# Turning the sign of the attention scores so that one fused instruction yields the negated row maximum

## The chip, the cores and the metric

The program runs on all 8 cores of one Trainium2 chip. Each core computes everything that the whole image needs and keeps an eighth of the query rows as its own. The metric is the device time of the slowest core in microseconds (us). The kernel before takes 246.48 us, the median of three runs (246.01 to 246.5).

## The reference

Sixteen images of 256 x 256 pass through three steps. A three-level Haar transform weighs its bands with a learnt softmax and is turned back into an image `h`. Then causal attention with 16 heads of 16 features is added to `h`, and at last a gated recurrence. The part that matters here is the attention on a layer-normed image, each image being 256 tokens of 256 features:

```python
score = jnp.einsum('bhnd,bhmd->bhnm', q, k) * scale
causal = jnp.tril(jnp.ones((S, S), dtype=bool))
score = jnp.where(causal, score, -jnp.inf)
attn = jax.nn.softmax(score, axis=-1)
```

## The kernel before, in words

The kernel is a software pipeline over images, written out by hand: every engine has its own program, and semaphores carry each dependence. Step `s` of the pipeline attends to image `s`, makes keys and values for image `s + 1`, prepares the features of image `s + 2` and finishes image `s - 1`. Within a step each engine's instructions stand in a fixed order, so an instruction that waits holds up all that follows it on that engine and nothing on the others. The order on TensorE is made by `pe_program`; VectorE (DVE), ScalarE (ACT) and GpSimd (POOL) loop over the same steps.

An image's scores are two blocks `m = 0, 1` in PSUM, one for each half of the heads, 128 rows (heads x own queries) by 384 columns: 128 columns for the queries of the first half of the image and 256 for those of the second half. The chain of one image runs over four engines:

- `spread_q` (L927, DVE) copies the queries into a block-diagonal `q_diag`, multiplying by the constant `head_mask`, which holds the factor `DH ** -0.5` for the features of each head and 0 elsewhere.
- `job_s` (L1339 and L1340, PE) multiplies `q_diag` with the keys into `scores`.
- `row_maxima` (L968 and L972, DVE) waits for a block's scores (`s_full`). For the 128 and the 256 columns it issues a `tensor_tensor_reduce` that adds the constant `causal` (0 or -1e30) in place and takes the row maximum into `row_max`. In the trace that is a custom instruction and a read of its accumulator. Then it waits on its own engine for that read (`max_step`) and multiplies the two maxima by -1 into `neg_max` (L972), which releases `max_ready`.
- `exps` (L627, ACT) waits for `max_ready` and computes `exp(score + neg_max)` and the row's sum, two activations a block.
- `invert_sums` (L978, DVE) and `normalise` (L635, ACT) divide by the sum; PE turns the probabilities (L1347), ACT copies them (L600), PE multiplies with the values (L1360, L1361), and DVE takes the result (L951, L957).

Behind `row_maxima` on DVE stand, in most steps, `take_xt_lo` (L983, the low part of the next features, for which PE's keys wait), `take_means`, `take_attention`, `invert_sums` and `image_dots` (L834, small products with their accumulator reads). In the last two steps `take_small` (L1028, the gates) follows it instead. DMA issues stand on the queues of SP and ACT at the start and of SP alone later, and none of them stands in or next to the lines above.

Of the kernel before, what the change touches and what calls it, by code (L numbers as in the profile page):

```python
# [10 lines left out]
ALU = mybir.AluOpType  # L11
ACT = mybir.ActivationFunctionType
# [3 lines left out]
P = 128  # L16
# [6 lines left out]
DH = D // HEADS  # L23
EPS = 1e-5
MASKED = -1e30
LOWEST = -3e38
ROOT_HALF = 0.5 ** 0.5

# [2 lines left out]
HPT = HEADS // KT  # L32
# [171 lines left out]
def build(nc, x, maps, a_map, consts, qkv, ffn, rest, tok_b, col_b, bo, out):  # L204
    ctx = ExitStack()
    with ctx:
        def sb(name, shape, dt=F32):
            return ctx.enter_context(nc.sbuf_tensor(name, shape, dt))

        def ps(name, shape):  # L210
            return ctx.enter_context(nc.psum_tensor(name, shape, F32))

        def sem(name):
            return ctx.enter_context(nc.semaphore(name))
# [4 lines left out]
        def constant(name):  # L219
            first, count = CONST_AT[name]  # L220
            return const[:, first:first + count]
# [3 lines left out]
        causal, pick, dot_norm = constant("causal"), constant("pick"), constant("dot_norm")  # L225
        head_mask, low16, high16 = constant("head_mask"), constant("low16"), constant("high16")
# [49 lines left out]
        v = sb("v", [P, V_RING, TILES, D])  # L276
        probs = sb("probs", [P, 2, KT, SC_W])
        probs_t = sb("probs_t", [P, KT, SC_W])
        row_max = sb("row_max", [P, 4])
        neg_max = sb("neg_max", [P, 4])  # L280
        row_sum = sb("row_sum", [P, 4])
        row_inv_sum = sb("row_inv_sum", [P, 4])
# [25 lines left out]
        scores = ps("scores", [P, KT, 512])  # L308
# [24 lines left out]
        own_in = [sem("own_in_even"), sem("own_in_odd")]  # L333
        xt_hi_ready, eps_added = sem("xt_hi_ready"), sem("eps_added")
        q_ready = sem("q_ready")
        s_full, max_step, max_ready, exp_done, inv_ready, probs_ready = (sem(k) for k in (
            "s_full", "max_step", "max_ready", "exp_done", "inv_ready", "probs_ready"))
        low_ready = sem("low_ready")
        own_step, h_ready, bn_done, mv_done, eps_done, rstd2_done, shift2_done, xn2_ready = (sem(k) for k in (
            "own_step", "h_ready", "bn_done", "mv_done", "eps_done", "rstd2_done", "shift2_done", "xn2_ready"))  # L340
# [201 lines left out]
        def _(act):  # L542
# [79 lines left out]
            def exps(n, m):  # L622

                act.wait_ge(max_ready, 2 * n + m + 1)
                for part, (first, end) in enumerate(((0, P), (P, SC_W))):
                    j = 2 * m + part
                    act.activation(probs[:, n % 2, m, first:end], scores[:, m, first:end], ACT.Exp,  # L627
                                   bias=neg_max[:, j:j + 1], accum_out=row_sum[:, j:j + 1]).then_inc(exp_done, 1)

            def normalise(n, m):  # L630
# [60 lines left out]
            def drain(s, to_add, to_gate):  # L691

                if attends(s):
                    normalise(s - 1, 0)
                    normalise(s - 1, 1)
                if to_gate is not None:
                    take_xt2(to_gate)
                if attends(s):
                    exps(s, 0)
                    exps(s, 1)  # L700
                if to_add is not None:
                    apply_ln2(to_add)
                if attends(s):
                    gate_tanh(scan_at(s, 0))
                if attends(s - 1):
                    take_probs_t(s - 1)
                if attends(s):
                    normalise(s, 0)
                    normalise(s, 1)
                if to_gate is not None and s < LAST_SCANS_FROM:  # L710
                    take_gates(to_gate)
                if s >= LAST_SCANS_FROM:
                    last_gate_tanh(scan_at(s, 0))
                elif not attends(s):
                    gate_tanh(scan_at(s, 0))
# [17 lines left out]
            for s in range(FIRST_STEP, LAST_STEP + 1):  # L733
# [27 lines left out]
                if attends(s):  # L761
                    exps(s, 0)
                    exps(s, 1)
# [20 lines left out]
        def _(dve):  # L784
# [177 lines left out]
            def row_maxima(n):  # L962

                for m in range(KT):
                    dve.wait_ge(s_full, 2 * n + m + 1)
                    for part, (first, end) in enumerate(((0, P), (P, SC_W))):
                        at = scores[:, m, first:end]
                        last = dve.tensor_tensor_reduce(at, at, causal[:, first:end], 1.0, LOWEST, ALU.add, ALU.max,  # L968
                                                        row_max[:, 2 * m + part:2 * m + part + 1])
                    last.then_inc(max_step, 1)  # L970
                    dve.wait_ge(max_step, 2 * n + m + 1)
                    dve.tensor_scalar(neg_max[:, 2 * m:2 * m + 2], row_max[:, 2 * m:2 * m + 2], -1.0, None, ALU.mult)\  # L972
                        .then_inc(max_ready, 1)

            def invert_sums(n):
                for m in range(KT):
# [113 lines left out]
            def drain(s):  # L1090

                to_add, to_gate = group_ending(BACK_GROUPS, s - 2), group_ending(BACK_GROUPS, s - 3)
                if to_add is not None:
                    add_attention(to_add)
                if s >= LAST_SCANS_FROM:
                    if to_gate is not None:
                        take_last_gates(to_gate)
                    next_state(scan_at(s, 0))
                    if to_gate is not None:
                        keep_x(to_gate)  # L1100
                    return
                if attends(s):
                    row_maxima(s)
                take_small(s, 0)
                if attends(s):
                    invert_sums(s)
                    next_state(scan_at(s, 0))
                elif attends(s - 1):
                    keep_x(group_ending(BACK_GROUPS, s - 4))
                if attends(s - 1):  # L1110
                    take_attention(s - 1)
                if not attends(s):
                    next_state(scan_at(s, 0))
# [305 lines left out]
def haar_matrix(n):  # L1419

    sums, rows, norms = np.eye(n), [], []
    for level in (1, 2, 3):
        rows.append(sums[0::2] - sums[1::2])
        sums = sums[0::2] + sums[1::2]
        norms.append(np.full(len(sums), 2.0 ** (-level / 2)))
    return np.concatenate(rows + [sums]), np.concatenate(norms + [norms[-1]])
# [14 lines left out]
def core_constants(core):  # L1441
    rows, norm = haar_matrix(P)
    cols, col_norm = haar_matrix(D)
    p = np.arange(P)
    token = p ^ core
    parts = {"row_fwd": rows.T, "row_inv": (rows * (norm ** 2)[:, None])[:, token], "ident": np.eye(P)}
    for name, first in (("map_rows1", 64), ("map_rows2", 96)):
        turn = np.eye(P)
        n = P - first
        sums, made, scale = np.eye(n), [], 1.0  # L1450
        for _ in range({64: 2, 96: 1}[first]):
            scale *= ROOT_HALF
            made.append((sums[0::2] - sums[1::2]) * scale)
            sums = sums[0::2] + sums[1::2]
        turn[first:, first:] = np.concatenate(made + [sums * scale])
        parts[name] = turn.T
    query = CORES * (p % OWN_T) + core
    diag = np.where(token[None, :] <= query[:, None], 0.0, MASKED)
    parts["causal"] = np.concatenate([diag, np.zeros((P, P)), diag], axis=1)
    level = np.where(p < 64, 1, np.where(p < 96, 2, np.where(p < 112, 3, 4)))  # L1460
    pick = np.zeros((P, 4, LOGITS))

    def col(lv, band):
        return {3: 3, 2: 6, 1: 9}[lv] + "hvd".index(band)

    for r in range(P):
        for b in range(4):
            lr, lc = level[r], b + 1
            if lr == 4 and lc == 4:
                c = 0  # L1470
            elif lr < lc:
                c = col(lr, "h")
            elif lr > lc:
                c = col(lc, "v")
            else:
                c = col(lr, "d")
            pick[r, b, c] = col_norm[(0, 128, 192, 224)[b]]
    parts["pick"] = pick.reshape(P, -1)
    for name, (first, end) in (("hi1", (0, 64)), ("lo1", (64, P)), ("hi2", (64, 96)), ("lo2", (96, P))):
        parts["rows_" + name] = ((p >= first) & (p < end))[:, None] * 1.0  # L1480
    own_cols = np.stack([np.ones(P), np.where(p < 64, ROOT_HALF, 1.0),
                         np.where(p < 64, 0.5, np.where(p < 96, ROOT_HALF, 1.0))], axis=1)
    parts["dot_norm"] = own_cols * norm[:, None] * np.array([2.0 ** -0.5, 0.5, 2.0 ** -1.5])
    parts["head_mask"] = (p[:, None] // DH == np.arange(HPT)) * DH ** -0.5
    parts["low16"] = (p[:, None] // DH % 2 == 0) * 1.0
    parts["high16"] = (p[:, None] // DH % 2 == 1) * 1.0
    orth = cols * col_norm[:, None]
    parts["col_haar"] = orth.T.reshape(KT, P, D).transpose(1, 0, 2).reshape(P, KT * D)
    return np.concatenate([parts[k] for k in CONST_SIZES], axis=1).astype(np.float32)
# [51 lines left out]
```

## Time and profile before

| what | value |
|---|---|
| median of three runs | 246.48 us (246.01 to 246.5) |
| the profiled execution | 246.07 us |
| its span, slowest core (core 0) | 244.3 us |
| spans of the eight cores | 240.8 to 244.3 us |
| busy: PE, DVE, ACT, POOL | 86%, 79%, 62%, 48% |

The span reaches from the first to the last instruction on the core, and 1.8 us of the execution lie around it. Busy shares are means over the whole span, so a stage has to be looked at by itself. PE's time is partly modelled, since matmuls overlap; PEld is the loading of weights. The chain that ended last is followed from the last instruction back to whatever released each step; a time that stands in it is a time that the end waits for.

### The profile page before, as it was taken

The page shows a single profiled execution, that of the slowest core. Times are in us where ns is not written, and L with a number is a line of the kernel's source. Part 1 is how long each engine was busy: PE and PEld are TensorE (multiplying, and loading weights), DVE is VectorE, ACT ScalarE, POOL GpSimd, SP SyncE. Part 2 cuts the span into 40 slices and gives each one's busy share as a digit, 9 for nine tenths or more (in the row PEclk, how much of TensorE's full clock was granted, in tenths as well). Part 3 has the DMA queues.
Part 4 walks back from the last instruction along what each step waited for, and adds up shares of the span by engine and source line. Part 5 has one row for each costly group of instructions (what it writes and reads, how often), then busy time and mean ns, then how long its engine had stood idle before and what let it go on. Part 6 is the DMA issues. An engine that isn't in the chain of part 4 may idle for free.

```text
span 244.2 us, 7112 instructions; the slowest of 8 cores (240.8 to 244.3 us)
## 1 busy us (share of the span) xinstructions
PE 209.9 (86%) x2480; PEld 179.7 (74%) x2480; DVE 192.7 (79%) x977; ACT 151.5 (62%) x493; POOL 117.8 (48%) x263
## 2 busy tenths in 40 slices
PE   8482777995998999799899999989999999888980
PEld 7241555873985886679798888989898999777870
DVE  1789884698999989989889999995686669854435
ACT  0151355765777995888689585968859566841012
POOL 0399019192939679988263843606744306001002
PEclk9999586798899999999999999999999999999996
DMA  6999910000000000000000000000000000000002
GB/s 147 319 298 327 363 42 15 1 7 0 8 0 9 4 6 5 1 8 7 3 7 3 8 4 7 5 3 8 4 5 4 8 3 0 4 3 3 3 3 86
DMA packets 4386, 10.62 MB, mean 43 GB/s; under 512 B 1408, under 2 KB 2688, under 8 KB 4096
## 3 DMA queue, kind: packets, MB, share of 16 engines
q1 hardware_dynamic: 3488, 9.80, 12.1%
q10 hardware_dynamic: 864, 0.37, 0.9%
q8 instruction: 20, 0.33, 0.6%
q14 instruction: 14, 0.11, 0.2%
HBM read 9.12 MB, written 0.52 MB: 39 GB/s over the span
## 4 chain that ended last, share of the span: by engine, by line
DVE 38%; PE 35%; ACT 11%; POOL 6%; issue 5%; DMA 3%; DVEq 0%; POOLq 0%
PE stage L1185 14%; DVE dot_junk L834 12%; ACT probs L627 5%; DVE scores L968 3%; DMA map_raw<-maps_in_d 3%; DVE q_diag L927 3%; PE small L1320 2%; PE scores L1340 2%; PE stage L1249 2%; PE stage L1201 2%; PE stage L1347 2%; PE small L1185 1%; PE small L1286 1%; POOL yh L456 1%; ACT yh L566 1%
## 5 line engine op out<-in xcount | busy, mean ns | idle before, releaser
L834 DVE CUSTOM_DVE_ANT_1 dot_junk<-yh,wmap 128x128 f32<-128x128 f32 (+1 forms) x144 | 46.1, 383 | 0.7 <-ACT yh L566 0.7
L627 ACT ACTIVATE probs<-scores,neg_max 128x128 f32<-128x128 f32 x64 | 26.4, 417 | 25.6 <-DVE neg_max L972 25.4
L467 POOL TENSOR_SCALAR var<-var 128x2 f32<-128x2 f32 x16 | 4.5, 278 | 63.5 <-ACT square_junk L609 63.4
L456 POOL TENSOR_SCALAR yh<-yh,band_s 128x64 f32<-128x64 f32 (+2 forms) x48 | 32.9, 702 | 0.0
L635 ACT ACTIVATE probs<-probs,row_inv_sum 128x128 f32<-128x128 f32 x64 | 23.9, 460 | 0.1
L1185 PE MATMUL stage<-xt_hi,wh_hi 128*128 128x256 f32 x64 | 20.4, 319 | 4.0 <-DVE xt_lo L983 4.0
L968 DVE CUSTOM_DVE_ANT_0 scores<-scores,const 128x128 f32<-128x128 f32 x64 | 21.7, 379 | 1.4 <-PE scores L1340 1.2
L1185 PE MATMUL stage<-wh_hi,xt_hi 128*128 128x256 f32 x64 | 19.3, 302 | 0.0
L1340 PE MATMUL scores<-k_t,q_diag 128*128 128x256 f32 x64 | 19.1, 380 | 0.0
L1185 PE MATMUL stage<-xt_lo,wh_hi 128*128 128x256 f32 x64 | 19.1, 298 | 0.0
L1185 PE MATMUL stage<-xt_hi,wh_lo 128*128 128x256 f32 x64 | 19.0, 297 | 0.0
L1201 PE MATMUL stage<-y,const 128*128 128x512 f32 x32 | 17.6, 639 | 1.2 <-DVE y L411 1.2
L1249 PE MATMUL stage<-yh,const 128*128 128x512 f32 x32 | 17.6, 637 | 1.2 <-ACT x_gate L677 1.2
L1185 PE MATMUL stage<-wh_hi,xt_lo 128*128 128x256 f32 x64 | 18.6, 290 | 0.0
L1185 PEld LDWEIGHTS stage<-xt_hi,wh_hi 128*128 128x128 f32 x64 | 13.1, 205 | 7.4 <-issue 3.9
L1185 PE MATMUL stage<-wh_lo,xt_hi 128*128 128x256 f32 x64 | 18.5, 288 | 0.0
L1286 PE MATMUL small<-c_parts,u_parts 128*128 128x64 bf16 x144 | 16.6, 190 | 0.9 <-issue 0.9
L1287 PE MATMUL small<-c_parts,u_parts 128*128 128x64 bf16 x144 | 16.6, 190 | 0.0
L1288 PE MATMUL small<-c_parts,u_parts 128*128 128x32 bf16 x144 | 16.5, 178 | 0.0
L1289 PE MATMUL small<-c_parts,u_parts 128*128 128x32 bf16 x144 | 16.4, 176 | 0.0
L517 POOL TENSOR_TENSOR ln<-ln,neg_half 128x1 f32<-128x1 f32 x5 | 3.0, 601 | 27.7 <-DVE ln L1001 27.7
L1286 PEld LDWEIGHTS small<-c_parts,u_parts 128*128 128x128 bf16 x144 | 13.8, 96 | 2.7 <-issue 2.6
(176 smaller groups left out, 736.8 us busy)
## 6 DMA issues: line engine op xcount, KB each, us to landing
xin<-x_in_d SPq DMA_DIRECT2D x8, 512.0 KB, 18.5
w_rest<-rest_in_d SPq DMA_DIRECT2D x1, 1280.0 KB, 17.3
w_ffn<-ffn_in_d SPq DMA_DIRECT2D x1, 1024.0 KB, 22.9
map_raw<-maps_in_d SPq DMA_DIRECT2D x1, 768.0 KB, 7.1
qkv_raw<-qkv_in_d SPq DMA_DIRECT2D x1, 768.0 KB, 11.6
const<-consts_in_d SPq DMA_DIRECT2D x1, 605.0 KB, 10.7
own<-xs SPq DMA_DIRECT2D x32, 16.1 KB, 1.8
out<-h SPq DMA_DIRECT2D x2, 128.0 KB, 1.8
```

The lines of the kernel that those rows point to most:

```text
L456: last = pool.tensor_scalar(yh[:, at, :, first:end], yh[:, at, :, first:end], band_s[:, n, b:b + 1], None, ALU.mult)
L627: act.activation(probs[:, n % 2, m, first:end], scores[:, m, first:end], ACT.Exp, bias=neg_max[:, j:j + 1], accum_out=row_sum[:, j:j + 1]) ...
L635: act.activation(probs[:, n % 2, m, first:end], probs[:, n % 2, m, first:end], ACT.Copy, scale=row_inv_sum[:, j:j + 1]).then_inc(probs_rea ...
L834: dve.tensor_tensor_reduce(junk, yh[:, at, :, first:end], weights, 1.0, 0.0, ALU.mult, ALU.add, level_dots[:, n, 0:1] if col == 9 else dot ...
L968: last = dve.tensor_tensor_reduce(at, at, causal[:, first:end], 1.0, LOWEST, ALU.add, ALU.max, row_max[:, 2 * m + part:2 * m + part + 1])
L1185: last = pe.matmul(dst, lhs, rhs, start=(n == 0), stop=(n == len(terms) - 1))
L1201: pe.matmul(bank("Y", n), row_fwd, y[:, n % Y_RING].rearrange("p i c -> p (i c)"), start=True, stop=True)\
L1249: pe.matmul(bank("Z", n), row_inv, yh[:, at].rearrange("p i c -> p (i c)"), start=True, stop=True)\
L1286: pe.matmul(both, u_parts[:, 0, w, k, cols], two, start=(k == 0), stop=False)
L1287: pe.matmul(both, u_parts[:, 1, w, k, cols], two, start=False, stop=False)
L1288: pe.matmul(main, u_parts[:, 0, w, k, cols], c_parts[:, k, 2, :], start=False, stop=False)
L1340: pe.matmul(scores[:, m, P:SC_W], q_diag[:, n % 2, m, 1, :], k_t[:, n % 2, m, :], start=True, stop=True)\
```

## The change

The scores are made with their sign turned: `head_mask` holds the negated factor, and `causal` holds +1e30 where a token is hidden. The `tensor_tensor_reduce` adds and takes the minimum, starting from +3e38, and writes it straight into `neg_max`, because the minimum of the negated scores is the negated maximum. The second reduction of a block releases `max_ready`. The instruction of L972, the wait in front of it, the semaphore `max_step` and the tensor `row_max` are gone. The exponential takes `scale=-1.0`, so that it still computes `exp(score - max)`.

```diff
-LOWEST = -3e38
+HIGHEST = 3e38
...
-                    act.activation(probs[:, n % 2, m, first:end], scores[:, m, first:end], ACT.Exp,
+                    act.activation(probs[:, n % 2, m, first:end], scores[:, m, first:end], ACT.Exp, scale=-1.0,
                                    bias=neg_max[:, j:j + 1], accum_out=row_sum[:, j:j + 1]).then_inc(exp_done, 1)
...
-                        last = dve.tensor_tensor_reduce(at, at, causal[:, first:end], 1.0, LOWEST, ALU.add, ALU.max,
-                                                        row_max[:, 2 * m + part:2 * m + part + 1])
-                    last.then_inc(max_step, 1)
-                    dve.wait_ge(max_step, 2 * n + m + 1)
-                    dve.tensor_scalar(neg_max[:, 2 * m:2 * m + 2], row_max[:, 2 * m:2 * m + 2], -1.0, None, ALU.mult)\
-                        .then_inc(max_ready, 1)
+                        last = dve.tensor_tensor_reduce(at, at, causal[:, first:end], 1.0, HIGHEST, ALU.add, ALU.min,
+                                                        neg_max[:, 2 * m + part:2 * m + part + 1])
+                    last.then_inc(max_ready, 1)
...
-    diag = np.where(token[None, :] <= query[:, None], 0.0, MASKED)
+    diag = np.where(token[None, :] <= query[:, None], 0.0, -MASKED)
...
-    parts["head_mask"] = (p[:, None] // DH == np.arange(HPT)) * DH ** -0.5
+    parts["head_mask"] = (p[:, None] // DH == np.arange(HPT)) * -(DH ** -0.5)
```

## Rows read from the trace of the kernel before

**Rows 1.** The page's head and part 1: busy time, share, instructions.

```profile
span 244.2 us, 7112 instructions; the slowest of 8 cores (240.8 to 244.3 us)
...
PE 209.9 (86%) x2480; PEld 179.7 (74%) x2480; DVE 192.7 (79%) x977; ACT 151.5 (62%) x493; POOL 117.8 (48%) x263
```

**Rows 2.** Busy us by stretch: start:end, length, PE, PEld, DVE, ACT, POOL, granted clock.

```profile
50.00:88.00 38.00, 32.78 (x283) 26.66 (x283) 36.42 (x192) 28.09 (x94) 26.21 (x56) 0.96 0.02 5
...
110.00:163.00 53.00, 52.21 (x634) 46.48 (x632) 49.94 (x276) 40.48 (x138) 27.23 (x57) 1.00 0.02 5
163.00:208.00 45.00, 44.02 (x687) 40.10 (x685) 31.73 (x155) 33.46 (x115) 20.02 (x51) 1.00 0.02 5
```

**Rows 3.** The page's part 4: shares by engine of the chain that ended last.

```profile
DVE 38%; PE 35%; ACT 11%; POOL 6%; issue 5%; DMA 3%; DVEq 0%; POOLq 0%
```

**Rows 4.** Pieces of that chain in order of time (start us, length us, what).

```profile
57.68 0.18 DVE neg_max L972
...
139.99 0.24 DVE neg_max L972
...
140.90 0.17 DVE neg_max L972
...
182.59 0.18 DVE neg_max L972
```

**Rows 5.** DVE in order of time, image 7's row maxima (start, length, instruction).

```profile
128.44 0.14 DVE L968 DVE_READ_ACCUMULATOR2_ANT row_max<- 128x1 f32 x1
128.44 0.47 DVE L968 CUSTOM_DVE_ANT_0 scores<-scores,const 128x256 f32<-128x256 f32 x1
128.82 0.14 DVE L968 DVE_READ_ACCUMULATOR2_ANT row_max<- 128x1 f32 x1
129.00 0.17 DVE L972 TENSOR_SCALAR neg_max<-row_max 128x2 f32<-128x2 f32 x1
129.07 0.29 DVE L968 CUSTOM_DVE_ANT_0 scores<-scores,const 128x128 f32<-128x128 f32 x1
...
129.66 0.14 DVE L968 DVE_READ_ACCUMULATOR2_ANT row_max<- 128x1 f32 x1
...
129.92 0.68 DVE L983 TENSOR_TENSOR xt_lo<-stage,xt_hi 128x512 fp32r<-128x512 f32 x1
```

**Rows 6.** ACT in order of time, the same stretch.

```profile
129.20 0.37 ACT L627 ACTIVATE probs<-scores,neg_max 128x128 f32<-128x128 f32 x1 [0.50 <-DVE neg_max L972]
```

**Rows 7.** All engines in order of time, image 2's row maxima.

```profile
77.26 0.61 POOL L411 TENSOR_TENSOR y<-xin 128x256 f32<-128x256 f32 x1
...
77.42 0.47 DVE L972 TENSOR_SCALAR neg_max<-row_max 128x2 f32<-128x2 f32 x1
...
77.92 0.37 ACT L627 ACTIVATE probs<-scores,neg_max 128x128 f32<-128x128 f32 x1 [1.31 <-DVE neg_max L972]
...
78.89 0.37 ACT L627 ACTIVATE probs<-scores,neg_max 128x128 f32<-128x128 f32 x1
```

**Rows 8.** ACT in order of time, image 3's second block.

```profile
87.33 0.37 ACT L627 ACTIVATE probs<-scores,neg_max 128x128 f32<-128x128 f32 x1 [0.21 <-DVE neg_max L972]
```

**Rows 9.** DVE groups by form: count, busy us, mean ns, idle us before them.

```profile
L834 DVE CUSTOM_DVE_ANT_1 dot_junk<-yh,wmap 128x256 f32<-128x256 f32 x48 | 20.2, 470 | 1.7 <-ACT yh L566 1.6
L968 DVE CUSTOM_DVE_ANT_0 scores<-scores,const 128x256 f32<-128x256 f32 x32 | 14.8, 464 | 0.0
L834 DVE DVE_READ_ACCUMULATOR2_ANT dots<- 128x1 f32 x144 | 11.4, 79 | 0.0
...
L968 DVE DVE_READ_ACCUMULATOR2_ANT row_max<- 128x1 f32 x64 | 9.0, 140 | 0.0
L972 DVE TENSOR_SCALAR neg_max<-row_max 128x2 f32<-128x2 f32 x32 | 7.0, 220 | 1.1
```

**Rows 10.** ACT groups by form, the same columns.

```profile
L684 ACT ACTIVATE gate<-pre 128x192 f32<-128x192 f32 x12 | 4.4, 368 | 3.9 <-DVE pre L1030 3.9
...
L781 ACT ACTIVATE xo<-xo 128x256 f32<-128x256 f32 x2 | 0.7, 416 | 2.5 <-DVE xo L1173 2.5
```

More of the change, by code:

```diff
@@ L278, in build @@
         probs_t = sb("probs_t", [P, KT, SC_W])
-        row_max = sb("row_max", [P, 4])
         neg_max = sb("neg_max", [P, 4])
@@ L335, in build @@
         q_ready = sem("q_ready")
-        s_full, max_step, max_ready, exp_done, inv_ready, probs_ready = (sem(k) for k in (
-            "s_full", "max_step", "max_ready", "exp_done", "inv_ready", "probs_ready"))
+        s_full, max_ready, exp_done, inv_ready, probs_ready = (sem(k) for k in (
+            "s_full", "max_ready", "exp_done", "inv_ready", "probs_ready"))
         low_ready = sem("low_ready")
```

## The prediction

> **What bounds the kernel now.** I read the page's head first: span 244.2 us on the slowest core, PE busy 86%, DVE 79% [rows 1]. Two engines that near to each other over the whole span say nothing about one stage, so I went to the busy time by stretch [rows 2]. From 50 to 88 us DVE is busy 36.42 of 38.00 us and PE 32.78. From 110 to 163 DVE is busy 49.94 of 53.00 us, with PE at 52.21. From 163 to 208 it turns: PE 44.02 of 45.00, DVE 31.73. So the middle is ruled by DVE, with PE close by, and the last third by PE. Third came the chain that ended last: DVE 38% of it, PE 35%, ACT 11% [rows 3]. Followed in order of time, it passes through the instruction that the change takes away, `neg_max` of L972, 15 times of the 32 that run, first at 57.68 and last at 182.59 us [rows 4]. By images these are: one piece in each of 0, 6, 9, 10 and 12, two in each of 1, 2, 3, 7 and 8, none in 4, 5, 11, 13, 14 and 15. None lies before 57 us and none after 183, so the load, the set-up and the drain gain nothing of their own.
>
> **What one block loses.** On DVE, where nothing is waited for, an instruction starts together with the accumulator read in front of it: both at 128.44 [rows 5]. At the end of a block it is otherwise: the read starts at 128.82, L972 at 129.00 and the next block's first reduction at 129.07. Without wait and L972 that reduction would stand at 128.82, so the block gives back 0.25 us; the second block gives 129.92 - 129.66 = 0.26, to `xt_lo`. Over all 32 blocks the rows have 7.0 us busy and 1.1 us idle before it, 8.1 together [rows 9], again 0.25 a block. That is DVE's own relief, and it counts only where the chain runs on DVE.
>
> Where ACT is what follows, the gain is smaller. The exponential starts at 129.20 behind L972 (129.00 + 0.17) [rows 5, 6]. After the change the read releases it, at 128.82 + 0.14 = 128.96, plus the same 0.03 of signalling: 128.99, a gain of 0.21 us.
>
> **Block by block along the chain.**
> - Images 1, 7 and 8, where DVE follows both pieces: 2 x 0.25 = 0.50 each. In image 8 the first piece is 0.24 instead of 0.17 long [rows 4], so 0.56 there. Together 1.56 us.
> - Images 0, 6, 9, 10 and 12, where ACT follows the first piece and its four exponential instructions run on: 5 x 0.21 = 1.05 us.
 ACT's first exponential, now at 77.92, would start behind the read at about 77.42. ACT then runs from it to the second block, which now waits for its own L972 until 78.89. It would follow at 77.42 + 0.92 = 78.34, so 0.55 us.
> - Image 3: ACT stands idle for 0.21 us ahead of the second block's exponential [rows 8], which L972 holds in the same way. That goes, and the first block's 0.21 comes on top: 0.42 us.
>
> The sum is 1.56 + 1.05 + 0.55 + 0.42 = 3.58 us. Between 88 and 110 us the chain has no such piece, so the shift is merely carried. Behind 163 PE runs almost without a break, all of its work starts earlier by what has been gained, and only image 12 adds to it.
>
> **What the other edits cost.** The minimum form of the reduction is in no row. The nearest are the maximum form, 464 ns for 256 columns, and the multiply-and-sum form, 470 ns [rows 9]: two quite different pairs of operations, 6 ns apart. Their accumulator reads differ more, 140 against 79 ns. Below, the minimum could save 0.06 us a read, 0.9 us over 15 blocks. Above, if its columns took twice as long, a block would lose 0.46 + 0.29 = 0.75 us [rows 5]. I take no difference, by the nearest row. The scale of -1 is an immediate. The rows with such a scale (0.5) are the gates' tanh, 368 ns for 192 columns; the last tanh, without one, takes 416 ns for 256 [rows 10]. Were the time proportional to the columns, 416 would shrink to 312 and the scale would cost 56 ns; did columns cost nothing, it would save 48 ns. Both rows fit one fixed part with 0.75 ns a column, so I take 0. At 56 ns, four exponentials in each of the seven images in which the chain goes through ACT would take 1.6 us back. The constants only change their values. No DMA moves, no queue is passed, and no wait is added: `max_ready` merely comes from an earlier instruction.
>
> **What is late next.** With DVE earlier by 0.5 us a step, PE is the next to hold. From 110 to 163 us the forecast wants 0.21 + 0.50 + 0.56 + 0.21 + 0.21 = 1.69 us. By PE's busy time only 53.00 - 52.21 = 0.79 us is free there; by its weight loads 53.00 - 46.48 = 6.52 [rows 2]. In the stretch that PE does rule, loads are 40.10 of 45.00, a share of 0.89 against 0.88 before it, so the loads alone do not clear PE. That the chain stays on DVE through most of that stretch speaks for room. I take 0.3 us off for this and for DVE instructions that newly meet POOL's, about one collision like image 2's (0.47 - 0.17).
>
> The Trainium skill, "Trainium Kernel Development and Optimization", section Performance Expectations, calls matmul busy time a bad measure and the share of weight loads a good one. By that 6.5 us are free and the 0.3 need not come off, which would make the gain 3.6.
>
> **The time.** 3.58 - 0.3 = 3.3 us. The profiled execution took 246.07 us, 244.3 of span and 1.8 around it, and would take 242.8. The median of the runs is 0.4 higher than that execution: 246.48 - 3.3 = 243.2 us.
>
> **The rivals.**
> - *Only the slot goes.* If DVE holds the next instruction back at a block's end whether or not it waits, what is saved is L972's own slot, 129.00 to 129.07, 0.07 us [rows 5]. 15 x 0.07 = 1.05, and the time is 245.4. Against it: reduction and read both start at 128.44, so nothing is held back where no wait stands. The Trainium skill, "VectorE: DVE Perf Modes", section The DRAIN you can't avoid, says that the next op waits for the pipe to empty and that a semaphore costs nothing extra. The trace differs: 0.18 us lie between read and L972, none between read and reduction. Chance 0.08.
> - *PE holds the middle.* The 1.69 us of 110 to 163 shrink to nothing, since every step there ends on PE. Then 3.58 - 1.69 = 1.9, and the time is 244.6; with the 0.79 us that busy time leaves free, 243.8. For it speaks 52.21 of 53.00; against it the chain. Chance 0.16.
> - *Nothing is seen.* Other paths a few tenths shorter take the chain's place from the first stretch on: 246.5. Against it: the pieces lie in ten images over 125 us, and DVE is busy 96% from 50 to 88. Chance 0.08.
> - *Slower: the minimum form is slow.* Gain and loss balance at 0.25 us a block, a third of the 0.75 that a doubling would cost, so from a lengthening by a third on the kernel is slower. At half as long again a block loses 0.375, 0.125 net, and 15 blocks come to 1.9 us: 248.4. At double it is 7.5 us: 254. For it speaks only that no row has this form; against it the 6 ns between the other two. Chance 0.08.
>
> **How the numbers follow.** The forecast has the remaining 0.60, with a range of its own of 242.3 to 244.2. Downward, the 0.9 us of a cheaper read on top of 3.58 gives 242.0, and a little for the scatter of the medians 241.8. Upward, the scale's 1.6 us and PE's 0.9 off the 3.58 leave 1.1, as the slot alone does: 245.4, and 245.8 with that scatter. The range 241.8 to 245.8 leaves out the cases without a gain, 0.16. A measurement of this kernel can tell about 0.2%, 0.5 us, from no change. Faster: 0.60 + 0.08 + 0.16 = 0.84; the same 0.08; slower 0.08.
>
> **What will show it.** L972 gone, and at a block's end the next DVE instruction starting with the accumulator read, shows the 0.25. The first exponential 0.03 us behind the read's end shows the 0.21. The min form at about 464 ns and the exponentials with their old lengths (0.37 for 128 columns) show that the edits cost nothing. The row maxima of image 10 should come about 3.1 us earlier than before, about 1.7 of it gained by 88 us. If they do, and the end comes less early, something behind 163 took it back. If the shift stops growing behind 110, PE holds the middle. The forecast is wrong if the reductions are longer, or if the gap behind the read stays with nothing in it.

## The result and the profile after

The changed kernel takes 242.91 us, the median of four runs (242.64 to 243.35), against 246.49 (246.01 to 247.07) for the kernel before beside it: a ratio of 0.9856 with a 95% interval of 0.9829 to 0.9882, or 3.6 us. The forecast was 243.2.

The head of the page after, its busy shares and its chain's shares by engine:

```profile
span 241.6 us, 7080 instructions; the slowest of 8 cores (234.6 to 241.6 us)
...
PE 211.3 (87%) x2480; PEld 181.2 (75%) x2480; DVE 184.8 (77%) x945; ACT 150.8 (62%) x493; POOL 118.5 (49%) x263
...
PE 42%; DVE 31%; ACT 11%; POOL 6%; issue 4%; DMA 3%; DVEq 0%; POOLq 0%
```

32 instructions are gone, DVE is busy 7.9 us less than in [rows 1], and the chain has moved from DVE (38% in [rows 3]) to PE (42%). Spans alone would mislead here: the slowest core is another one, and the eight lie 7 us apart. The first reduction of two cores (columns of a line's answer: count, min/median/max ns, first and last start) shows why:

```profile
core 0 of [0, 1, 2, 3, 4, 5, 6, 7], span 234.6 us
...
L967 DVE CUSTOM_DVE_ANT_0 scores<-scores,const x64: 284/394/467, 50.8 to 200.2; 128x128 f32<-128x128 f32 x32, 128x256 f32<-128x256 f32 x32
```

```profile
core 3 of [0, 1, 2, 3, 4, 5, 6, 7], span 241.6 us
...
L967 DVE CUSTOM_DVE_ANT_0 scores<-scores,const x64: 285/395/467, 57.6 to 207.0; 128x128 f32<-128x128 f32 x32, 128x256 f32<-128x256 f32 x32
```

Counted from each core's own first instruction, core 3 begins image 0's row maxima 6.8 us later than core 0 and ends 7.0 us later. From there on all cores are alike: from the first row maximum to the last instruction (called the *main stretch* below, worked out from the start of the first reduction and the end of the last instruction in each core's trace, median of the eight cores) the kernel before takes 187.42 us and the changed one 183.95, with no core more than 0.07 us away. The gain is 3.47 us there, and the main stretch tells apart tenths that the medians of whole executions can't. Medians of whole executions and ratios below leave out slow executions, in which some cores ran longer at a lower clock; in the two of them that were profiled (images 0, 6, 9, 10 and 12 alone; images 2 and 3 alone) only one core stands apart, about 1.6 us above the median main stretch.

Image 7's row maxima on DVE, and the first exponential on ACT, answer to [rows 5] and [rows 6] (start, length, instruction):

```profile
127.49 0.14 DVE L967 DVE_READ_ACCUMULATOR2_ANT neg_max<- 128x1 f32 x1
127.54 0.30 DVE L967 CUSTOM_DVE_ANT_0 scores<-scores,const 128x128 f32<-128x128 f32 x1
...
128.14 0.14 DVE L967 DVE_READ_ACCUMULATOR2_ANT neg_max<- 128x1 f32 x1
128.14 0.69 DVE L979 TENSOR_TENSOR xt_lo<-stage,xt_hi 128x512 fp32r<-128x512 f32 x1
```

```profile
127.67 0.37 ACT L626 ACTIVATE probs<-scores,neg_max 128x128 f32<-128x128 f32 x1 [0.29 <-DVE neg_max L967]
```

`xt_lo` starts with the accumulator read, where 0.26 us lay between them. The second block's reduction follows 0.05 us behind the start of the read, since now PE's scores, done at 127.50, are what it waits for. ACT starts 0.04 us behind the read's end (127.63). The groups of the line (by form) have the old lengths: 463 ns for the minimum over 256 columns against 464 in [rows 9], and 367 ns for an exponential over 128 columns, the 0.37 us of [rows 6].

```profile
L967 DVE CUSTOM_DVE_ANT_0 scores<-scores,const 128x256 f32<-128x256 f32 x32 | 14.8, 463 | 0.0
```

```profile
L626 ACT ACTIVATE probs<-scores,neg_max 128x128 f32<-128x128 f32 x32 | 11.7, 367 | 21.6 <-DVE neg_max L967 21.6
```

By stretch (start:end, length, PE, PEld, DVE, ACT, POOL, granted clock), beside [rows 2]:

```profile
110.00:163.00 53.00, 52.42 (x660) 46.42 (x659) 48.27 (x270) 40.96 (x139) 26.76 (x55) 1.00 0.02 5
163.00:208.00 45.00, 44.17 (x702) 40.78 (x701) 30.51 (x154) 33.47 (x113) 20.09 (x51) 1.00 0.02 5
```

DVE gives up 1.7 us of its busy time between 110 and 163, PE gains a little, and the clock is at 1.00, its 2.4 GHz level, in both. The work behind has moved ahead, so the same window holds somewhat later work (660 matmuls on record against 634).

### The profile page after: what moved, and what is told of

Read it like the earlier page. It is cut to its first block, busy times and chain, and to the rows that moved or that the text cites. A ratio compares the mean times of both kernels' runs of the same rounds, so it can differ in the third digit from the quotient of the medians.

```text
span 241.6 us, 7080 instructions; the slowest of 8 cores (234.6 to 241.6 us)
## 1 busy us (share of the span) xinstructions
PE 211.3 (87%) x2480; PEld 181.2 (75%) x2480; DVE 184.8 (77%) x945; ACT 150.8 (62%) x493; POOL 118.5 (49%) x263
## 4 chain that ended last, share of the span: by engine, by line
PE 42%; DVE 31%; ACT 11%; POOL 6%; issue 4%; DMA 3%; DVEq 0%; POOLq 0%
PE stage L1181 16%; DVE dot_junk L833 11%; ACT probs L626 4%; PE stage L1245 3%; DMA map_raw<-maps_in_d 3%; PE scores L1336 3%; PE stage L1197 2%; PE small L1316 2%; PE stage L1343 2%; DVE q_diag L926 2%; PE small L1282 2%; DVE scores L967 2%; PE small L1181 2%; POOL yh L455 1%; PE small L1283 1%
## 5 line engine op out<-in xcount | busy, mean ns | idle before, releaser
L967 DVE CUSTOM_DVE_ANT_0 scores<-scores,const 128x128 f32<-128x128 f32 x64 | 21.0, 384 | 1.3 <-PE scores L1336 1.2
```

## The experiments

Most kernels are the changed one with a copy put back in some images: the first one (`e3`) shows the edit, and the list of images is what the others vary. Main stretches stand beside 187.42 (before) and 183.95 (changed).

**The minimum form and the scale alone.** Everything of the change, but the minima go through a copy with its wait, as L972 did:

```diff
+                    copied = n in COPIED
+                    into = row_min if copied else neg_max
...
-                                                        neg_max[:, 2 * m + part:2 * m + part + 1])
+                                                        into[:, 2 * m + part:2 * m + part + 1])
+                    if copied:
+                        last.then_inc(max_step, 1)
+                        dve.wait_ge(max_step, 2 * COPIED.index(n) + m + 1)
+                        last = dve.tensor_scalar(neg_max[:, 2 * m:2 * m + 2], row_min[:, 2 * m:2 * m + 2], 1.0, None,
+                                                 ALU.mult)
                     last.then_inc(max_ready, 1)
```

> Turned scores, the minimum form and the scale of -1 as in the changed kernel, but in all 16 images the minima are first written to a tile of their own, DVE waits for them and a multiplication by 1.0 takes them on to the negated maximum, as L972 did. Theory (the minimum form and the scale cost nothing): the time of the kernel before, 246.5, within 0.5. Rival (the minimum form or the scale has a price of its own that the gain covers): slower than before by that price, 1.6 us for a scale of 56 ns, 1.9 for a reduction half as long again.

Measured: main stretch 187.40; whole executions 245.87 us, ratio to the kernel before 0.9994 (0.9958 to 1.003). The minimum, the constants and the scale cost nothing that shows, and the whole gain is the copy with its wait. The copy costs what it did in [rows 9], 7.0 us busy and 1.1 idle:

```profile
L977 DVE TENSOR_SCALAR neg_max<-row_min 128x2 f32<-128x2 f32 x32 | 7.0, 220 | 1.1
```

**The instruction without its wait.**

```diff
+        unread = sb("unread", [P, IMAGES, KT, 2])
...
                     last.then_inc(max_ready, 1)
+                    dve.tensor_scalar(unread[:, n, m, :], neg_half[:, :], -1.0, None, ALU.mult)
```

> The changed kernel, with one instruction more behind each block's reductions on DVE: a multiplication of a constant 128x2 into a place that nothing reads, with no wait in front of it and nobody behind it. Theory (wait and instruction together make the 0.25 us): such an instruction by itself takes its slot, about 0.07 us a block on DVE and nothing on ACT's path, since the exponential is released ahead of it. On the chain only the blocks that DVE follows pay, 6 to 8 of them: 0.4 to 0.6 us, and 0.3 more for each that meets POOL, so 243.3 to 244.3 against 242.9 of the changed kernel. Rival (only the slot was worth anything): all 15 blocks of the chain lose what they had won, and the time is that of the kernel before, 246.5.

Measured: main stretch 184.83, 0.88 us above the changed kernel; whole executions 242.99, ratio 0.9872 (0.9825 to 0.9919). In order of time, first image 2 on DVE and POOL, then image 7 on DVE:

```profile
77.39 0.64 DVE L971 TENSOR_SCALAR unread<-neg_half 128x2 f32<-128x2 f32 x1
77.40 0.60 POOL L411 TENSOR_TENSOR y<-xin 128x256 f32<-128x256 f32 x1
```

```profile
127.97 0.14 DVE L968 DVE_READ_ACCUMULATOR2_ANT neg_max<- 128x1 f32 x1
127.97 0.16 DVE L971 TENSOR_SCALAR unread<-neg_half 128x2 f32<-128x2 f32 x1
128.05 0.29 DVE L968 CUSTOM_DVE_ANT_0 scores<-scores,const 128x128 f32<-128x128 f32 x1
```

The slot is 0.08 us, started together with the read. The rival (only the slot was worth anything) falls: 0.88 of 3.47 comes back, not all of it. Only the steps of images 1, 2 and 8 pay, 0.21, 0.34 and 0.36 us, and in each of the three the instruction meets POOL: in image 2 it takes 0.64 us and ends with POOL's L411, in images 1 and 8 the first one takes 0.28 and 0.41. So most of what comes back is the meeting with POOL and not the slot.

**The wait without its instruction.**

```diff
                     last.then_inc(max_ready, 1)
+                    dve.wait_ge(max_ready, 2 * n + m + 1)
```

> The changed kernel, with only the wait put back on DVE: behind each block's reductions DVE waits for its own accumulator read, and no instruction follows from it. Theory: the next instruction on DVE starts about 0.18 us behind the start of the accumulator read instead of with it. ACT is released as early as in the changed kernel. The blocks that DVE follows lose 0.18 each; with 6 to 8 of them on the chain that is 1.1 to 1.4 us, so about 244.2. Rival (a wait costs nothing extra, since the next instruction is held back anyway): 242.9, as the changed kernel.

Measured: main stretch 184.68, 0.73 us above the changed kernel; whole executions 243.59, ratio 0.9892 (0.985 to 0.9934). On DVE, at a block's end:

```profile
127.05 0.14 DVE L967 DVE_READ_ACCUMULATOR2_ANT neg_max<- 128x1 f32 x1
127.22 0.30 DVE L967 CUSTOM_DVE_ANT_0 scores<-scores,const 128x128 f32<-128x128 f32 x1
```

The wait takes 0.17 us and the slot 0.08: the 0.25 in its two parts. The Trainium skill, "VectorE: DVE Perf Modes", section The DRAIN you can't avoid, has a semaphore behind each of eight copies on DVE cost nothing extra; behind an accumulator read the trace has 0.17 us with the wait and 0 without it, and the measurement decides. The price on the main stretch was over-forecast (1.1 to 1.4): the steps of images 1 (0.30) and 8 (0.36) pay, those of 12 and 14 about 0.05 each, and image 7 nothing, because its step no longer ends on DVE (below). In both of these kernels ACT is released as early as in the changed one, and together they cost 1.61 of the 3.47. What the earlier exponentials are worth shows in images 0, 6, 9 and 10, whose steps keep their whole gain of 0.24 to 0.26 in both kernels, 0.99 us together. The rest is known by subtraction only.

**The copy held up by POOL.** The copy of `e3` in all images, but with one operand in PSUM:

```diff
+            for m in range(KT):
+                dve.memset(scores[:, m, SC_W:SC_W + 2], 1.0)
...
-                        last = dve.tensor_scalar(neg_max[:, 2 * m:2 * m + 2], row_min[:, 2 * m:2 * m + 2], 1.0, None,
-                                                 ALU.mult)
+                        last = dve.tensor_tensor(neg_max[:, 2 * m:2 * m + 2], scores[:, m, SC_W:SC_W + 2],
+                                                 row_min[:, 2 * m:2 * m + 2], ALU.mult)
```

> As the kernel with the copy in all images, wait included, but the copy is a product of the minima with ones that lie in PSUM, so that one of its two operands comes from there, as with the reductions. Theory (the copy of SBUF alone is held up while POOL works in SBUF, which is why L972 takes 0.47 us in images 2 and 3): the copies of images 2 and 3 take what the others take, and up to 0.30 + 0.12 + 0.29 us come off 187.42, so 186.8. Rival (whatever DVE runs there is stretched): the copies stay at 0.3 to 0.5 us there, and it is 187.4.

Measured: main stretch 186.38; whole executions 246.02, ratio 0.996 (0.9907 to 1.0013), which alone would tell nothing. The copies of this kernel, and below those of the kernel before (min/median/max ns):

```profile
L979 DVE TENSOR_TENSOR neg_max<-scores,row_min x32: 158/160/163, 56.6 to 208.5; 128x2 f32<-128x2 f32 x32
```

```profile
L972 DVE TENSOR_SCALAR neg_max<-row_max x32: 168/170/575, 57.7 to 210.5; 128x2 f32<-128x2 f32 x32
```

Not one copy is stretched any more, so the rival falls, and the main stretch is 1.02 us shorter than with the copy in SBUF alone (`e3`). The steps of images 2, 4, 5 and 14 give 0.44, 0.22, 0.23 and 0.16, more than the images 2 and 3 that the expectation counted, and that of image 8 loses 0.10. How much of the 3.47 this is can only be estimated: the changed kernel gains 0.07 in image 5, and the lesser of the two gains in each step comes to some 0.9 us that was not the copy's place in the order but its meeting POOL. In the trace of the kernel before, on the slowest core, all ten copies of more than 0.2 us end within 0.03 us of a POOL instruction that had begun ahead of them.

The copy here is also another operation, a product of two tensors. That it is the place of the operand that counts, and not the operation, shows in the kernel before, where a difference of two tensors that both lie in SBUF, 0.18 us in six of its eight places, is held up as well:

```profile
98.74 0.41 DVE L897 TENSOR_TENSOR logit<-logit,tok_max 128x24 f32<-128x24 f32 x1
```

```profile
98.64 0.49 POOL L512 TENSOR_SCALAR h<-h,own 128x256 f32<-128x256 f32 x1
```

The Trainium skill, "SBUF — State Buffer", section SBUF: two separate sides, tells of a pair of ports that GpSimd and a two-port Vector op hold for a whole instruction, the loser waiting. The trace agrees in the length: 0.64 us against POOL's instruction, 0.16 without. Which of the two came first there can't be read from it, since the recorded starts (77.39 for DVE, 77.40 for POOL) lie 0.01 us apart.

**Only the images off the chain.** `COPIED` is all but 4, 5, 11, 13, 14 and 15.

> As the kernel with the copy in all images, but the copy and its wait are left out in images 4, 5, 11, 13, 14 and 15, the six through which the chain of the kernel before does not pass by the instruction taken away. Theory (only what lies on the chain counts): no gain, 246.5 within 0.5. Rival (DVE's relief counts wherever it falls, since a saved 0.25 us lets all that follows start earlier): 12 of 32 blocks, so 12/32 of 3.6 us, 1.3, and 245.2.

Measured: main stretch 187.15, 0.27 us of gain; whole executions 245.96, ratio 0.9991 (0.9951 to 1.0031). The 1.3 us of the rival aren't there. But 0.27 is not nothing, and nearly all of it is in one place, the step of image 14, which goes from 4.94 to 4.70 us, as in the changed kernel. The chain of the kernel before has at that place a piece that it calls issue, time in which the engine waits for nothing that the profile shows:

```profile
208.17 0.95 issue
```

In order of time, DVE and PE there have:

```profile
208.79 0.23 DVE L1052 TENSOR_TENSOR c_parts<-c_rest,c_parts 128x64 bf16<-128x64 f32 x1
...
209.12 0.19 PE L1286 MATMUL small<-c_parts,u_parts 128*128 128x64 bf16 x1 [0.95 <-issue]
```

PE starts 0.10 us behind the end of DVE's `c_parts` (209.02), which that matmul reads and for which `job_small` waits. In DVE's order it stands behind image 14's row maxima.

**Image 14 alone.** `COPIED` is all but 14.

> Copy and wait are left out in image 14 alone. Theory A (the chain's piece of 0.95 us called issue, from 208.17 us, hides a wait of PE for DVE's split of the state, which stands behind image 14's row maxima): 0.2 to 0.25 us off 187.42, so 187.2, all of it in the step of image 14. Theory B (that piece is PE's own, and the 0.27 of the six images off the chain is spread over them): under 0.1.

Measured: main stretch 187.18, 0.24 of gain, all of it in the step of image 14 (4.70); whole executions 245.77, ratio 0.9986 (0.9932 to 1.004). Theory A has the number and the place, and the wait in the piece was one for DVE. But the path goes through ACT. DVE's `pre` (L1028), which follows the row maxima, starts 1.94 us behind image 14's first reduction in the kernel before and 1.95 here, where it waits for PE. What comes earlier is the second reciprocal, for which `invert_sums` waits for the exponentials. In the kernel before (first reduction at 204.00), ACT's last sum and then that reciprocal:

```profile
206.67 0.20 ACT L627 ACTIVATION_READ_ACCUMULATOR probs<-scores,neg_max 128x1 f32 x1
206.91 0.17 DVE L978 RECIPROCAL row_inv_sum<-row_sum 128x2 f32<-128x2 f32 x1
```

In this one (first reduction at 204.07):

```profile
206.35 0.21 ACT L629 ACTIVATION_READ_ACCUMULATOR probs<-scores,neg_max 128x1 f32 x1
206.77 0.15 DVE L984 RECIPROCAL row_inv_sum<-row_sum 128x2 f32<-128x2 f32 x1
```

Counted from the first reduction, the reciprocal starts 0.21 us earlier, no longer behind ACT, and all that follows on DVE up to `c_parts` with it. The two kernels with half of the pair put back agree: ACT is released early in both, and they lose 0 and 0.06 of this step's 0.24.

**Only the images on the chain.** `COPIED` is 4, 5, 11, 13, 14 and 15.

> As the kernel with the copy in all images, but copy and wait are left out in the ten images 0 to 3, 6 to 10 and 12, through which the chain of the kernel before passes by the instruction taken away. Theory (only what lies on the chain counts): nearly the whole gain. From the first row maximum to the end, which differs by no more than 0.1 us between the cores of one profile, the kernel before takes 187.42 us and the changed one 183.95; the other six images alone gave 187.15. So 187.42 - (3.47 - 0.27) = 184.2. Rival (relief adds up over all blocks): 20/32 of 3.47, 185.25.

Measured: main stretch 183.99; whole executions 243.31, ratio 0.9861 (0.9803 to 0.9919). Twenty blocks give 3.43 of 3.47 us, the other twelve 0.27 alone and 0.04 on top of these. That these come so near to 3.47 is in part luck. Image 14's 0.24 is missing here (its step takes 4.94 again), and steps 4 to 7 make up for it: they give 0.17, 1.38, -1.12 and 0.54, together 0.97, where the changed kernel has 0.34, 0.07, 0.25 and 0.09, together 0.75. With the copies of images 4 and 5 in place, image 6's row maxima come 1.4 us sooner behind image 5's, and most of that is lost again in the next step; what moves there wasn't tried.

**Three groups of them.** `COPIED` is all but 1, 7 and 8; all but 0, 6, 9, 10 and 12; all but 2 and 3.

> Copy and wait are left out in images 1, 7 and 8 alone, the three where DVE's next instruction follows both pieces in the chain. Theory of the prediction: 0.50 + 0.50 + 0.56 = 1.56 us off 187.42, so 185.9. Rival (PE holds the step of image 7): image 7's 0.5 shrinks to 0.1, as in the changed kernel, where that step went from 11.01 to 10.92 us; then 186.3. If the step of image 7 gives 0.5 here, PE takes over only after the shift that the images ahead of it have gathered.

> Copy and wait are left out in images 0, 6, 9, 10 and 12 alone, the five where ACT follows the first piece. Theory: 0.21 us each, 1.05 off 187.42, so 186.4; in the changed kernel the steps of 0, 6, 9 and 10 each gave 0.24 to 0.26 and that of 12 gave 0.09, so a little over 1.0 can be. Rival (these images gain only on the shoulders of the others): under 0.5.

> Copy and wait are left out in images 2 and 3 alone. The prediction gave them 0.55 and 0.42 us, 0.97 together, so 186.45 from the first row maximum to the end. By the remainder of the runs so far (3.43 for the ten images, 1.06 for 1, 7 and 8, 1.05 for 0, 6, 9, 10 and 12) they give 1.32, so 186.1. Which of the two it is tells whether the missing part of image 7 was made up here or comes from the images acting together.

Measured: 186.36 for the first, 1.06 us of gain, where 1.56 was forecast: image 1 gives 0.44, image 8 0.53, and image 7 only 0.09 (11.01 to 10.92), exactly as in the changed kernel. So PE takes over that step at once, not only after a shift that others have gathered. 186.37 for the second, 1.05 us as forecast. 186.44 for the third, 0.98 against the forecast's 0.97. Whole executions: 244.95 and 245.41 us for the first two, with ratios of 0.9939 (0.9905 to 0.9974) and 0.9945 (0.9901 to 0.9989); the third has a single one, 243.24 us, and no ratio. The three groups have 3.09 us one by one and 3.43 together (`e5`). The missing 0.34 arises only when all act together, and it lies in steps 4 to 7: 0.97 in `e5` against 0.09, 0.27 and 0.24 in the three. In the third, as in `e5`, the bounds of these steps move (steps 4 to 7 give -0.30, 1.70, -1.46 and 0.30), so that there image 7's step gains though its copy stands. What one of the steps 4 to 7 gains is therefore not always its own image's, and that PE holds image 7's step is shown for the changed kernel and the first group alone.

Why image 7 gives so little there stands in the changed kernel's chain, in order of time, between the row maxima of images 6 and 8:

```profile
116.47 0.66 ACT probs L626 x3
...
119.76 1.12 PE stage L1245 x2
...
122.18 2.92 PE stage L1181 x24
...
132.28 1.49 PE stage L1181 x12
...
133.79 0.59 ACT k_t L590
...
137.89 0.21 DVE scores L967
```

Before, the chain of that time ran on DVE through both of image 7's pieces:

```profile
129.00 0.17 DVE neg_max L972
...
129.84 0.17 DVE neg_max L972
```

Now it goes from image 6's exponentials to PE at 119.76, stays there past image 7's row maxima (126.90) and returns to DVE by way of ACT only ahead of image 8.

**Scores laid out by part.** A try for more, built on what follows ACT's release: the two blocks' 128 columns in one bank, their 256 in the other, and all three engines go by part (DVE's lines of the edit, those of ACT and PE cut):

```diff
...
-                for m in range(KT):
-                    dve.wait_ge(s_full, 2 * n + m + 1)
-                    for part, (first, end) in enumerate(((0, P), (P, SC_W))):
-                        at = scores[:, m, first:end]
+                for part, (first, end) in enumerate(((0, P), (P, SC_W))):
+                    dve.wait_ge(s_full, 2 * n + part + 1)
+                    for m in range(KT):
+                        at = scores[:, part, m * (end - first):(m + 1) * (end - first)]
...
```

> The changed kernel with scores laid out by part: the 128 columns of both blocks in one PSUM bank, the 256 of both in the other, and PE, DVE and ACT go through them part by part. The same work in the same number of instructions. Theory (a first exponential released earlier counts where ACT follows): the first release comes behind two reductions of 128 columns (2 x 0.21 and a read) instead of one of 128 and one of 256 (0.21 + 0.38 and a read), 0.17 us earlier, in some five images; and where DVE waits for PE (images 3 and 12) it starts 0.2 us earlier. Up to 1.2 us off 183.95, so about 183.0. Rival (the second release, now behind 512 columns, or the reciprocals, now behind the third and fourth exponential, hold instead): 183.95 or more.

Measured: main stretch 183.70, 0.25 us better than the changed kernel; whole executions 242.11 us, ratio to the kernel before 0.9825 (0.9761 to 0.989). That interval holds the changed kernel's ratio, so only the main stretch puts it ahead. Of the 1.2 us hoped for, 0.31 come up to image 3 and 0.28 between images 10 and 12; 0.16 are lost between 3 and 6 and 0.21 behind 12. The first release is earlier as forecast: the first exponential stands 0.63 to 0.64 us behind the image's first reduction, against 0.76 to 0.78 in the changed kernel, in all images but 3 (0.81). The losses fit the rival, but no run shows which of its two waits makes them.

## Why the prediction was right, and where it missed

By image, the gain in the step from one row maximum to the next (median of the cores), beside the forecast:

| image | forecast | changed kernel |
|---|---|---|
| 0 | 0.21 | 0.24 |
| 1 | 0.50 | 0.44 |
| 2 | 0.55 | 0.67 |
| 3 and 4 | 0.42 | 0.35 |
| 5 | 0 | 0.07 |
| 6, 9 and 10 | 0.63 | 0.75 |
| 7 | 0.50 | 0.09 |
| 8 | 0.56 | 0.53 |
| 12 | 0.21 | 0.09 |
| 14 | 0 | 0.24 |
| sum | 3.58 | 3.47 |

- **0.25 us a block on DVE, 0.21 for ACT:** as forecast. The two kernels that put back one half each show 0.08 for the slot and 0.17 for the wait. The first exponential stands 0.96 us behind the image's first reduction before and 0.76 to 0.77 after, where POOL doesn't disturb it: 0.20.
- **The other edits cost nothing:** as forecast, 187.40 against 187.42. For the scale the reason given proved nothing, since any two rows fit a fixed part and a price a column; that it costs nothing is shown by the copy in all images.
- **Only what lies on the chain counts:** right in the large (3.43 of 3.47 for the ten images, in part by luck) with one miss. Image 14 was counted at nothing, since the chain showed only issue there, and it gives 0.24 by way of ACT's exponentials.
- **Images 1, 7 and 8, 1.56 us:** this step failed in image 7. PE holds its step, and 0.41 us of the term were not there (1.06 when these three images alone are changed). The rival *PE holds the middle* was true of one step in that stretch, and the others there gave what they had been given.
- **Images 2 and 3, 0.97 us:** right in sum, but 0.67 comes in image 2 and nothing in image 3's own step (0.01), only behind it.
- **Image 12, 0.21:** over-sized, 0.09; what limits it wasn't tried.
- **The row maxima of image 10, 3.1 us earlier, about 1.7 of it by 88 us:** 2.88 earlier, counted from image 0's, with 1.36 gained up to image 4's row maxima and 1.70 up to image 5's.
- **The 0.3 us taken off:** the reason given was PE and new collisions with POOL. PE alone took 0.41 in image 7; POOL did the opposite, since taking the copy away removed collisions, some 0.9 us by the copy with one operand in PSUM. The prediction saw the stretched copies in images 2 and 3 and counted them, but took POOL for a loss elsewhere. So that the 3.3 comes near to 3.47 is in part misses that cancel: by the table the terms that fell short lack 0.69 us, and those that gave more add 0.58.
- **The rivals:** *only the slot* fell by the two halves and by the result (242.91 where it has 245.4), *nothing is seen* by the result, *slower* by the copy in all images.

## What to carry to other kernels

A short instruction that waits for its own engine costs more than its length: here 0.25 us of DVE's time for an instruction of 0.17, made up of 0.17 for the wait and 0.08 for its slot, and its consumer gains 0.20 from not having it. Look for a form in which the earlier instruction makes the wanted value itself (a minimum of negated values), and count only the places where the chain passes. Where the chain says issue, look at what the waiting instruction reads before taking the time for the engine's own, and follow that back further still; and where two engines are equally busy, expect some step to change hands at once.

## What the hardware showed that was not expected

- A copy of two columns on DVE, 0.17 us otherwise, took up to 0.58 us while POOL worked in SBUF, and never over 0.163 with one operand in PSUM. A difference of two tensors in SBUF was held up in the same way (0.41 for 0.18), so the operation doesn't set the copy apart. Nor is all work in SBUF held up: the reciprocals of two columns (L978) kept to 0.14 to 0.17 us throughout, three of them beside a POOL instruction that outlasted them.
- The eight cores of one execution begin the first image's row maxima up to 6.8 us apart, each counted from its own first instruction, and then run alike to within 0.07 us. Which core is the slowest is decided before the main stretch. Core 0, the earliest, had a mean granted clock of 0.93 over its first 50 us and core 3, the latest, 0.83; what share of the 6.8 us the clock has, and what share the load, no run shows. Comparing stretches of the trace behind it is far sharper than comparing executions.
